# Post-processing of a fused GNN attention and MoE kernel spread over one batch more

## The chip, the cores and the metric

One core of one Trainium2 chip. The metric is device time in microseconds of one execution; lower is better. Three executions of the kernel before took 482.56, 482.61 and 484.09 us.

## The reference, cut to what matters

`x` has 4096 rows of 128 numbers; `adj` is 4096 x 4096 int32 of zeros and ones.

```python
x = x + gnn(layernorm(x), adj, ...)     # attention over adj, then elu, proj, logmap0, sigmoid, expmap0
x = x + moe(layernorm(x)[None], ...)    # 8 experts, the best 2 of each row

# end of gnn
h_prime = softmax(where(adj > 0, e, MASK_FILL)) @ h
emb = proj(elu(h_prime), c)
out = expmap0(sigmoid(logmap0(emb, c)), c)

# moe
top_w, top_i = top_k(xf @ Wg + bg, 2)
top_w = softmax(top_w)
for e in range(E):
    h = gelu(xf @ W1[e] + b1[e])
    out = out + w_dense[:, e:e + 1] * (h @ W2[e] + b2[e])
```

`logmap0` and `proj` need roots and a log of the row's norm, `expmap0` a root and an exp: small chains of instructions on 4 numbers a partition.

## The kernel before, in words

**Attention stage.** The 4096 rows are 32 tiles of 128, and 4 tiles make a batch: 8 batches, 0 to 7. Of each batch 8 pieces of `adj`, 1 MB each, are loaded by SP into 4 buffers `raw` (L329, L366, L371); a load waits for the mask of the piece four before it. VectorE (DVE) turns a piece into `mask` (`make_mask`, L961). The first four pieces make half 0 of the sum over nodes, the others half 1; there is one `mask` buffer of 8 pieces, so pieces 0 to 3 of batch b+1 are written once half 0 of batch b has been multiplied, pieces 4 to 7 after half 1. TensorE (PE) multiplies (`attend`, L518, 64 matmuls a batch, 16 to a quarter of a batch).

**What follows attention, for one batch.**
1. ScalarE (ACT) evicts the sums (`evict`); PE turns them (`rows_of_sums`, L543); DVE copies and divides (`take`, `divide`).
2. elu: ACT's `elu_exp` (L758 to L762) and DVE's `elu` (L1193).
3. log: `square_y` (ACT, L767), `log_bounds` (DVE, L1198), `log_roots` (ACT L689, then DVE), `log_theta` (ACT), `log_scale` (DVE, L1211).
4. `sigmoid` (ACT, L771 to L779, with a table load ahead and one behind), which also sums squares.
5. exp: `exp_bound` (DVE, L1216), `exp_norm` (ACT), `exp_root` (DVE, L1221), `exp_of_norm` (ACT), `residual` (DVE, L1229 to L1240, into a tile `x1`).
6. LayerNorm: `square_x1` (ACT, L785 to L790, which also copies `x1` to `x`), `variance` (DVE, L1244), `deviation` (ACT), `norm_scale` (DVE), `normalise` (ACT, L798, into `xrow`).
7. Routing: `turn` (PE, L569), `copy_turned` (ACT, L748), `gate` (PE, L575), `choice1` (DVE, L1263 to L1274), `gate_exp` (ACT, L752), `choice2` (DVE, L1278 to L1288; its second half waits for `gate_exp`), `places` (PE, L583, waits for `both`, L1282), `place` (DVE, L1292 to L1302).
8. Dispatch: GpSimd (POOL) sends the rows of `xrow` to their experts' regions with 8 indirect DMAs a batch (L463), after a short instruction `still` (L454).

**What sets the order.** Each engine runs its instructions in the order in which they are written, and waits in that order. The functions `batch` of PE (L590), ACT (L825) and DVE (L1320) write these steps between each other by hand. While DVE makes the masks of batch b (pieces 4 to 7, then 0 to 3 of b+1), the engines work on elu and log and sigmoid of b-1, exp and LayerNorm of b-2, and routing of b-3. `c` below is b-1. In the middle (from batch 4 on) PE, ACT, DVE and POOL run loops of two batches. When attention is done, what is left follows in an order of its own.

**Expert stage.** When all rows have been dispatched (SP, L385 to L387), 72 tiles of rows go through the experts (L624 to L674), the results are sent back (L471), added to `x` and stored.

Of the kernel before, what the change touches and what calls it, by code (L numbers as in the profile page):

```python
# [16 lines left out]
P = 128  # L17
# [32 lines left out]
FIRST = 6  # L50
AHEAD = FIRST + RAWS
# [30 lines left out]
def gnn_moe_kernel(nc, x_rows, xT_in, adjT, wg_in, wgT_in, wa_in, waT_in, a2_in, gate_in, bg_in, w1_in, b1_in, w2_in, b2_in, out):  # L82
# [4 lines left out]
    with ExitStack() as ctx:  # L87
# [75 lines left out]
        ty = sb("ty", [P, GB, D])  # L163
# [20 lines left out]
        slot = sb("slot", [P, 2, TOP * GB], U32)  # L184
# [9 lines left out]
        still = sb("still", [P, 6])  # L194
# [75 lines left out]
        s_bas = sem("log_act_steps")  # L270
        s_bcs = sem("exp_act_steps")
        s_tt = sem("xl_turned")
# [10 lines left out]
        s_sc = [sem(f"rows_dispatched{i}") for i in range(2)]  # L283
# [3 lines left out]
        s_ec = sem("exp_dve_steps")  # L287
        s_ch = sem("choice_dve_steps")
# [23 lines left out]
        def _(sp):  # L312
# [72 lines left out]
            for i in range(2):  # L385
                sp.wait_ge(s_sc[i], 16 * TOP * GB * NB // 2)
# [31 lines left out]
        def _(pool):  # L418
# [37 lines left out]
            with pool.Fori(0, NB // 2) as o:  # L456
                for par in range(2):
                    pool.wait_ge(s_sl, 2 * o + par + 1)
                    pass_wait(par, s_sp)
                    for c in range(TOP):  # L460
                        for k in range(GB):
                            i = c * GB + k
                            pool.indirect_dma_start(disp, bass.IndirectOffsetOnAxis(slot[:, par, i:i + 1], axis=0),  # L463
                                                    xrow[:, par, k, c, :], None).then_inc(s_sc[par], 16)
            with pool.Fori(0, SLOTS // 4) as o:
                for j in range(4):
                    s = 4 * o + j
                    pool.wait_ge(s_ys, s + 1)
                    pool.wait_ge(s_yi, s + 1)
                    pass_wait(2 + j, s_yp)  # L470
                    pool.indirect_dma_start(planes, bass.IndirectOffsetOnAxis(yid[:, j:j + 1], axis=0),  # L471
                                            ys[:, j, :], None).then_inc(s_yo[j], 16)
# [3 lines left out]
        def _(pe):  # L476
# [80 lines left out]
            def spread_u():  # L557

                pe.wait_ge(s_ub, 1)
                mmul(ps[5][:, 128:256], ty[0:1, 1, :], ones[0:1, :], start=True, stop=True).then_inc(s_hp, 1)  # L560

            def sum_h():
                pe.wait_ge(s_ub, 2)
                mmul(ps[5][:, 256:384], ty[:, 0, :], vc[:, P:P + D], start=True, stop=True).then_inc(s_hp, 1)

            def turn(b, par):
                pe.wait_ge(s_xl, b + 1)
                for k in range(GB):
                    m = pe.transpose(ps[4][:, k * P:(k + 1) * P], xrow[:, par, k, 0, 0:D], ident[:])  # L569
                m.then_inc(s_tt, 1)  # L570
# [19 lines left out]
            def batch(b, par, route=True):  # L590
# [12 lines left out]
                attend(b, 1, par, 3 * Q, HALF)  # L603
# [6 lines left out]
            batch(1, 1, False)  # L610
            batch(2, 0, False)

            pe.wait_ge(s_gw, 32)
            batch(3, 1)
            with pe.Fori(2, NB // 2) as o:
                for par in range(2):
                    batch(2 * o + par, par)
# [60 lines left out]
        def _(act):  # L678
# [75 lines left out]
            def elu_exp(b, par, st):  # L754
# [5 lines left out]
                st.step(act.activation(ty[:], ta[:], ACT.Relu, scale=-1.0))  # L760
                act.activation(te[:, par], ty[:], ACT.Exp, scale=-1.0)
                act.activation(ta[:], ta[:], ACT.Relu).then_inc(s_e2, 1)  # L762

            def square_y(b):
                act.wait_ge(s_y1, b + 1)
                for k in range(GB):
                    m = act.activation(sqj[:, k, 0:DC], ty[:, k, 1:D], ACT.Square, accum_out=bv[:, 0, k:k + 1])  # L767
                m.then_inc(s_y2, 1)

            def sigmoid(b, par, st):  # L770
                act.preload_act_table_set("sigmoid_and_others")  # L771
                act.wait_ge(s_al2, b + 1)
                for k in range(GB):
                    st.did(act.activation(te[:, par, k, :], ty[:, k, :], ACT.Sigmoid, scale=bv[:, 8, k:k + 1]))
# [6 lines left out]
            def square_x1(b, par, st):  # L781

                act.wait_ge(s_x1, b + 1)
                for k in range(GB):
                    st.did(act.activation(x[:, bass.ds(GB * b + k, 1), :], x1[:, par, k:k + 1, :], ACT.Copy,  # L785
                                          accum_out=bv[:, 18, k:k + 1]))
                st.settle()
                st.step(act.activation(bv[:, 17, :], bv[:, 18, :], ACT.Copy, scale=-1.0 / D))
                for k in range(GB):
                    m = act.activation(junk[:, 0, k, :], x1[:, par, k, :], ACT.Square, bias=bv[:, 17, k:k + 1],  # L790
# [3 lines left out]
            def normalise(b, par):  # L794

                act.wait_ge(s_ns, b + 1)
                for k in range(GB):
                    m = act.activation(xrow[:, par, k, :, 0:D], x1[:, par, k:k + 1, :].to_broadcast([P, TOP, D]),  # L798
# [3 lines left out]
            BAS, BCS = 10, 7  # L802

            def log_steps(b):
                return Steps(act, s_bas, BAS * b)

            def exp_steps(b):
                return Steps(act, s_bcs, BCS * b)

            def log_roots(b, st):  # L810
                functions(st, s_r, 2 * b + 1, s_ra, *root(bv[:, 4:7, :], bv[:, 1:4, :]))
# [4 lines left out]
            def exp_norm(b, st):  # L816
                functions(st, s_rc, 2 * b + 1, s_rca, *root(bv[:, 11, :], bv[:, 10, :]))
# [4 lines left out]
            def deviation(b, st):  # L822
                functions(st, s_var, b + 1, s_varr, *root(bv[:, 20, :], bv[:, 19, :]))

            def batch(b, par, exp=True, route=True):  # L825


                lst, est = log_steps(b - 1), exp_steps(b - 2)
                evict(b - 1, 1 - par)
                if route:  # L830
                    copy_turned(b - 3)
                if exp:
                    exp_norm(b - 2, est)
                elu_exp(b - 1, 1 - par, lst)
                if exp:
                    exp_of_norm(b - 2)
                    square_x1(b - 2, par, est)
                square_y(b - 1)
                if route:
                    gate_exp(b - 3)  # L840
                log_roots(b - 1, lst)
                if exp:
                    deviation(b - 2, est)
                log_theta(b - 1)
                if exp:
                    normalise(b - 2, par)
                    assert est.n == BCS, est.n
                sigmoid(b - 1, 1 - par, lst)
                assert lst.n == BAS, lst.n

            batch(1, 1, exp=False, route=False)
            batch(2, 0, route=False)
            batch(3, 1)
            with act.Fori(2, NB // 2) as o:
                for par in range(2):
                    batch(2 * o + par, par)

            l, m, r = NB - 1, NB - 2, NB - 3
            lst, est, mst = log_steps(l), exp_steps(l), exp_steps(m)
            evict(l, l % 2)  # L860
            exp_norm(m, mst)
            exp_of_norm(m)
            copy_turned(r)
            elu_exp(l, l % 2, lst)
            gate_exp(r)
            square_y(l)
            log_roots(l, lst)
            log_theta(l)
            square_x1(m, m % 2, mst)
            deviation(m, mst)  # L870
            sigmoid(l, l % 2, lst)
            exp_norm(l, est)
            exp_of_norm(l)
            normalise(m, m % 2)
            square_x1(l, l % 2, est)
            deviation(l, est)
            gate_exp(m)
            normalise(l, l % 2)
# [52 lines left out]
        def _(v):  # L931
# [258 lines left out]
            def elu(b, par):  # L1190

                v.wait_ge(s_e2, b + 1)
                STT(out=ty[:], in0=te[:, par], scalar=-1.0, in1=ta[:], op0=ALU.add, op1=ALU.add).then_inc(s_y1, 1)  # L1193
# [33 lines left out]
            def residual(b, par, st):  # L1227
# [5 lines left out]
                if not (isinstance(b, int) and b < 2):  # L1233

                    v.wait_ge(s_xl, b - 1)
                for k in range(GB):
                    st.did(STT(out=x1[:, par, k:k + 1, 1:D], in0=te[:, par, k:k + 1, 1:D], scalar=bv[:, 15, k:k + 1],
                               in1=x[:, bass.ds(GB * b + k, 1), 1:D], op0=ALU.mult, op1=ALU.add))
                first = x[:, bass.ds(GB * b, GB), 0:1].rearrange("p t a -> p (t a)")
# [290 lines left out]
```

## Time and profile before

| | us |
|---|---|
| median of three executions | 482.61 |
| the profiled execution | 482.62 |
| its span | 480.9 |
| busy: PE, DVE, ACT, POOL | 330.4, 296.5, 274.9, 172.8 |

The span is the time between the first and the last instruction that the profile shows. In the page's rows "idle before, releaser" gives how long an engine waited and for whom. A row of the timeline has the start, the duration, engine, line, operation and count, and in brackets the idle time before it; a count over 1 means that equal instructions in a row are merged. Instructions on one engine overlap a little at their ends, so the distance between two starts is at times shorter than a duration.

### The profile page before, as it was taken

The page shows a single profiled execution, that of the slowest core. Times are in us where ns is not written, and L with a number is a line of the kernel's source. Part 1 is how long each engine was busy: PE and PEld are TensorE (multiplying, and loading weights), DVE is VectorE, ACT ScalarE, POOL GpSimd, SP SyncE. Part 2 cuts the span into 40 slices and gives each one's busy share as a digit, 9 for nine tenths or more (in the row PEclk, how much of TensorE's full clock was granted, in tenths as well). Part 3 has the DMA queues.
Part 4 walks back from the last instruction along what each step waited for, and adds up shares of the span by engine and source line. Part 5 has one row for each costly group of instructions (what it writes and reads, how often), then busy time and mean ns, then how long its engine had stood idle before and what let it go on. Part 6 is the DMA issues. An engine that isn't in the chain of part 4 may idle for free.

```text
span 480.9 us, 9557 instructions
## 1 busy us (share of the span) xinstructions
PE 330.4 (69%) x2149; PEld 289.8 (60%) x2149; DVE 296.5 (62%) x1180; ACT 274.9 (57%) x1018; POOL 172.8 (36%) x242
## 2 busy tenths in 40 slices
PE   1711999885959696986943022079999999999800
PEld 0611778663737464675832022079999999999800
DVE  0598917666685866777645355616666666666435
ACT  1253603546567476756576862048787788878700
POOL 5000000000008163442714417606666666667700
PEclk9975899987969879695986555569999999999955
DMA  3999877998979797989921001212222222222179
GB/s 98 362 396 394 288 325 280 371 403 296 395 244 389 268 365 309 325 336 319 323 106 39 28 18 51 84 45 68 69 77 66 76 67 66 66 66 77 46 224 311
DMA packets 40639, 97.79 MB, mean 203 GB/s; under 512 B 5922, under 2 KB 28704, under 8 KB 32160
## 3 DMA queue, kind: packets, MB, share of 16 engines
q1 hardware_dynamic: 36112, 87.94, 51.5%
q0 software_dynamic: 4496, 9.52, 5.4%
q8 instruction: 10, 0.16, 0.1%
q14 instruction: 21, 0.17, 0.1%
HBM read 85.29 MB, written 12.14 MB: 203 GB/s over the span
## 4 chain that ended last, share of the span: by engine, by line
issue 48%; PE 29%; POOL 17%; SPq 2%; DMA 2%; DVE 0%; POOLq 0%
POOL disp L463 15%; PE ps L639 14%; PE ps L648 13%; SPq L409 2%; PE ps L630 2%; DMA yplane<-planes 1%; DMA disp<-xrow,slot 0%; DMA planes<-ys,yid 0%; POOL still L454 0%; DMA xs<-disp 0%; POOLq L87 0%; POOL spare L425 0%; SPq L390 0%; POOL pad L426 0%; DVE x L1491 0%
## 5 line engine op out<-in xcount | busy, mean ns | idle before, releaser
L527 PE MATMUL ps<-mask,g 128*128 128x512 f32 x448 | 127.8, 444 | 11.3 <-issue 5.7
L527 PEld LDWEIGHTS ps<-mask,g 128*128 128x128 f32 x448 | 93.5, 215 | 35.0 <-issue 8.8
L454 POOL TENSOR_TENSOR still<-nhalf 128x1 f32<-128x1 f32 x80 | 20.4, 255 | 251.5 <-DVE slot L1302 206.3
L889 ACT ACTIVATE hT<-ps,b1c 128x128 f32<-128x128 f32 x288 | 81.8, 375 | 2.5 <-PE ps L639 2.2
L966 DVE TENSOR_SCALAR mask<-raw 128x2048 fp32r<-128x2048 int32 x64 | 77.3, 1222 | 5.1 <-DMA raw<-in_adjT 4.6
L463 POOL DMA_INDIRECT disp<-xrow,slot x64 | 73.3, 1146 | 18.3 <-issue 18.0
L639 PE MATMUL ps<-xsT,w1c 128*128 128x128 f32 x576 | 78.4, 280 | 0.0
L471 POOL DMA_INDIRECT planes<-ys,yid x72 | 72.9, 1013 | 13.7 <-issue 13.3
L648 PE MATMUL ps<-w2c,hT 128*128 128x128 f32 x576 | 75.8, 275 | 0.0
L639 PEld LDWEIGHTS ps<-xsT,w1c 128*128 128x128 f32 x576 | 72.1, 197 | 0.1
L648 PEld LDWEIGHTS ps<-w2c,hT 128*128 128x128 f32 x576 | 69.9, 192 | 0.0
L1448 DVE TENSOR_SCALAR w1c<-w 128x512 f32 x72 | 31.4, 436 | 46.1 <-issue 32.9
L899 ACT ACTIVATE ys<-ya,xs 128x128 f32<-128x128 f32 x72 | 29.5, 410 | 24.4 <-DVE ya L1463 23.4
L1454 DVE TENSOR_SCALAR w2c<-w 128x512 f32 x72 | 32.3, 449 | 8.5 <-PE ps L648 7.8
L630 PE MATMUL ps<-ident,xs 128*128 128x128 f32 x72 | 20.3, 282 | 18.8 <-DMA xs<-disp 18.8
L905 ACT ACTIVATE xsT<-ps 128x128 f32<-128x128 f32 x72 | 21.8, 303 | 19.1 <-PE ps L630 19.1
L689 ACT ACTIVATE bv<-bv 128x4 f32<-128x4 f32 (+1 forms) x40 | 8.1, 202 | 33.5 <-DVE bv L1206 24.6
L583 PE MATMUL ps<-both,ltri 128*128 128x8 bf16 x32 | 3.4, 173 | 30.8 <-DVE both L1282 30.8
L758 ACT ACTIVATE ta<-tk,bv 128x128 f32<-128x128 f32 x32 | 10.2, 391 | 24.7 <-DVE bv L1188 24.7
L583 PEld LDWEIGHTS ps<-both,ltri 128*128 128x128 bf16 x32 | 2.7, 104 | 33.2 <-DVE both L1282 33.2
L1463 DVE TENSOR_TENSOR ya<-ps,b2c 128x128 f32<-128x128 f32 x72 | 20.3, 282 | 3.5 <-PE ps L648 3.5
L630 PEld LDWEIGHTS ps<-ident,xs 128*128 128x128 f32 x72 | 10.6, 147 | 19.1 <-issue 17.9
(224 smaller groups left out, 502.2 us busy)
## 6 DMA issues: line engine op xcount, KB each, us to landing
raw<-in_adjT SPq DMA_DIRECT2D x64, 1024.0 KB, 7.3
xs<-disp SPq DMA_DIRECT2D x72, 65.0 KB, 1.8
w<-in_w SPq DMA_DIRECT2D x2, 2048.0 KB, 9.3
yplane<-planes SPq DMA_DIRECT2D x16, 256.0 KB, 4.4
x<-in_x_rows SPq DMA_DIRECT2D x4, 512.0 KB, 10.9
xT<-in_xT SPq DMA_DIRECT2D x4, 512.0 KB, 11.4
out<-x SPq DMA_DIRECT2D x8, 256.0 KB, 4.3
planes<-ys,yid POOLq DMA_INDIRECT x72
```

The costliest lines, as they stand in the source:

```text
L463: pool.indirect_dma_start(disp, bass.IndirectOffsetOnAxis(slot[:, par, i:i + 1], axis=0), xrow[:, par, k, c, :], None).then_inc(s_sc[par], 16)
L471: pool.indirect_dma_start(planes, bass.IndirectOffsetOnAxis(yid[:, j:j + 1], axis=0), ys[:, j, :], None).then_inc(s_yo[j], 16)
L527: m = mmul(ps[par][:], g[:, k, HALF * h + a, :], edges[:, a], start=(h == 0 and a == 0 and k == 0), stop=(h == 1 and a == HALF - 1 and k = ...
L630: pe.transpose(ps[(4, 7)[j % 2]][:, 0:P], xs[:, j, 0:D], ident[:]).then_inc(s_T, 1)
L639: m = mmul(ps[j % 4][:, k * P:(k + 1) * P], w1c[:, j % 4, k * P:(k + 1) * P], xsT[:, j % 4, :], start=True, stop=True)
L648: m = mmul(ps[5 + j % 2][:, 0:D], hT[:, j % 4, k * P:(k + 1) * P], w2c[:, j % 4, k * P:(k + 1) * P], start=(k == 0), stop=(k == HK - 1))
L889: m = act.activation(hT[:, j % 4, k * P:(k + 1) * P], ps[j % 4][:, k * P:(k + 1) * P], ACT.Gelu, bias=b1c[:, j % 4, k:k + 1])
L899: act.activation(ys[:, j % 4, :], ya[:, j % 2, :], ACT.Copy, scale=xs[:, j, D:D + 1]).then_inc(s_ys, 1)
L905: act.activation(xsT[:, j % 4, :], ps[(4, 7)[j % 2]][:, 0:P], ACT.Copy).then_inc(s_Tc, 1)
L966: TS(mask[:, q, :], raw[:, q % RAWS, :], 0, None, ALU.is_gt).then_inc(s_mask, 1)
L1448: TS(w1c[:, j % 4, :], w1[:, bass.ds(e * H, H)], 1.0, None, ALU.mult)
L1454: TS(w2c[:, j % 4, :], w2[:, bass.ds(e * H, H)], 1.0, None, ALU.mult)
```

## The change

With c = b-1 for the batch whose attention has just ended: the log of c stays; sigmoid and exp are those of c-1, LayerNorm of c-2, routing of c-3 (before: sigmoid of c, exp and LayerNorm of c-1, routing of c-2). `ty` gets two buffers, `xrow` and `slot` three instead of two. `residual` writes to `x` in place, `x1` is gone, and the copies of `square_x1` go to a scratch tile `junk`. The loops of PE, ACT, DVE and POOL over batches are written out. When attention is done, four routings are left instead of three.

```diff
+XR = 3
...
-        xrow = at("xrow", [P, 2, GB, TOP, ROW], F32, SCR)
-        te = at("te", [P, 2, GB, D], F32, SCR + 8320)
-        x1 = at("x1", [P, 2, GB, D], F32, SCR + 12416)
+        xrow = at("xrow", [P, XR, GB, TOP, ROW], F32, SCR)
+        te = at("te", [P, 2, GB, D], F32, SCR + 12480)
...
-        ty = sb("ty", [P, GB, D])
+        ty = sb("ty", [P, 2, GB, D])
...
# sync
-            for i in range(2):
-                sp.wait_ge(s_sc[i], 16 * TOP * GB * NB // 2)
+            for i in range(XR):
+                sp.wait_ge(s_sc[i], 16 * TOP * GB * len(range(i, NB, XR)))
...
# tensor: batch(b), c = b - 1
-                attend(b, 0, par, 0, Q, wait_sums=not (isinstance(b, int) and b < 2))
-                if route:
-                    turn(b - 3, 1 - par)
-                attend(b, 0, par, Q, 2 * Q)
-                rows_of_sums(b - 1, 1 - par)
-                attend(b, 0, par, 2 * Q, HALF)
-                if route:
-                    gate(b - 3)
-                attend(b, 1, par, 0, 3 * Q)
-                if route:
-                    places(b - 3)
-                attend(b, 1, par, 3 * Q, HALF)
+                attend(b, 0, par, 0, Q, wait_sums=b >= 2)
+                rows_of_sums(c, 1 - par)
+                if c >= 3:
+                    turn(c - 3)
+                attend(b, 0, par, Q, 3 * Q)
+                if c >= 3:
+                    gate(c - 3)
+                attend(b, 0, par, 3 * Q, HALF)
+                attend(b, 1, par, 0, 2 * Q)
+                if c >= 3:
+                    places(c - 3)
+                attend(b, 1, par, 2 * Q, HALF)
...
-            for b in (NB - 3, NB - 2, NB - 1):
-                turn(b, b % 2)
+            for b in range(NB - 4, NB):
+                turn(b)
                 gate(b)
                 places(b)
...
# scalar
+            def batch(c):
+                evict(c, c % 2)
+                if c >= 2:
+                    square_x1(c - 2)
+                if c >= 3:
+                    copy_turned(c - 3)
+                elu_exp(c)
+                if c >= 2:
+                    deviation(c - 2)
+                square_y(c)
+                if c >= 2:
+                    normalise(c - 2)
+                log_roots(c)
+                if c >= 1:
+                    sigmoid(c - 1)
+                if c >= 3:
+                    gate_exp(c - 3)
+                log_theta(c)
+                if c >= 1:
+                    exp_norm(c - 1)
+                    exp_of_norm(c - 1)
+
+            for c in range(NB):
+                batch(c)
+            l, m, n = NB - 1, NB - 2, NB - 3
+            square_x1(m)
+            deviation(m)
+            sigmoid(l)
+            copy_turned(n)
+            normalise(m)
+            exp_norm(l)
             exp_of_norm(l)
+            gate_exp(n)
+            square_x1(l)
+            deviation(l)
+            copy_turned(m)
             gate_exp(m)
+            normalise(l)
+            copy_turned(l)
             gate_exp(l)
...
# vector
+            def batch(b):
+                c = b - 1
...
+                if b < NB:
+                    make_mask(b, 4)
+                    make_mask(b, 5)
+                take(c)
+                divide(c, elu_steps(c))
+                if c >= 2:
+                    variance(c - 2)
+                if b < NB:
+                    make_mask(b, 6)
+                elu(c)
+                if c >= 2:
+                    norm_scale(c - 2)
+                if b < NB:
+                    make_mask(b, 7)
+                if c >= 3:
+                    choice1(c - 3, cst)
+                log_bounds(c, lst)
+                if b < NB - 1:
+                    make_mask(b + 1, 0)
+                if c >= 3:
+                    choice2(c - 3, cst)
+                log_roots(c, lst)
+                if b < NB - 1:
+                    make_mask(b + 1, 1)
+                    make_mask(b + 1, 2)
+                if c >= 1:
+                    exp_bound(c - 1)
+                if c >= 3:
+                    place(c - 3)
+                log_scale(c)
+                if b < NB - 1:
+                    make_mask(b + 1, 3)
+                if c >= 1:
+                    exp_root(c - 1, est)
+                    residual(c - 1, est)
...
+            for b in range(1, NB + 1):
+                batch(b)
+            l, m, n = NB - 1, NB - 2, NB - 3
...
             variance(m)
+            norm_scale(m)
             exp_bound(l)
             exp_root(l, est)
+            choice1(n, nch)
+            residual(l, est)
+            choice2(n, nch)
+            place(n)
             variance(l)
+            norm_scale(l)
+            choice1(m, mch)
+            choice2(m, mch)
+            place(m)
+            choice1(l, lch)
+            choice2(l, lch)
+            place(l)
```

## Rows read from the trace of the kernel before

**Rows 1.** The profile's page, part 4: shares of the span in the last-ending chain.
```profile
POOL disp L463 15%; PE ps L639 14%; PE ps L648 13%; SPq L409 2%; PE ps L630 2%; DMA yplane<-planes 1%; DMA disp<-xrow,slot 0%; DMA planes<-ys,yid 0%; POOL still L454 0%; DMA xs<-disp 0%; POOLq L87 0%; POOL spare L425 0%; SPq L390 0%; POOL pad L426 0%; DVE x L1491 0%
```

**Rows 2.** Windows: length, busy us of PE, PEld, DVE, ACT, POOL; PEclk, DMA, GB/s.
```profile
89.00:115.60 26.60, 17.91 (x72) 13.87 (x73) 16.71 (x47) 15.02 (x58) 0.00 (x0) 0.88 0.92 360
...
169.90:197.20 27.30, 21.51 (x99) 16.74 (x99) 19.58 (x73) 17.32 (x62) 11.54 (x9) 0.81 0.89 330
...
249.50:311.40 61.90, 11.61 (x86) 9.87 (x86) 32.97 (x181) 31.38 (x106) 32.44 (x36) 0.55 0.14 44
```

**Rows 3.** Timeline of DVE: a mask of batch 2, U(4), and one steady batch.
```profile
91.11 1.23 DVE L966 TENSOR_SCALAR mask<-raw 128x2048 fp32r<-128x2048 int32 x1 [1.94 <-DMA raw<-in_adjT]
...
143.59 2.37 DVE L966 TENSOR_SCALAR mask<-raw 128x2048 fp32r<-128x2048 int32 x2
...
174.62 0.17 DVE L1216 TENSOR_SCALAR bv<-bv 128x4 f32<-128x4 f32 x1 [1.55 <-ACT vec L777]
...
177.81 0.43 DVE L1176 COPY tk<-ps 128x258 f32<-128x258 f32 x1 [1.89 <-PE ps L548]
...
179.73 0.18 DVE L1188 RECIPROCAL bv<-tk 128x4 f32<-128x4 f32 x1
...
183.17 0.69 DVE L1193 SCALAR_TENSOR_TENSOR ty<-te,ta 128x512 f32<-128x512 f32 x1 [1.45 <-ACT ta L762]
...
185.58 0.18 DVE L1263 TENSOR_TENSOR lg<-ps,bgb 128x32 f32<-128x32 f32 x1
...
186.97 1.23 DVE L966 TENSOR_SCALAR mask<-raw 128x2048 fp32r<-128x2048 int32 x1
189.03 0.17 DVE L1244 TENSOR_SCALAR bv<-bv 128x4 f32<-128x4 f32 x1 [0.84 <-ACT vec L790]
190.20 0.17 DVE L1198 TENSOR_SCALAR bv<-bv 128x4 f32<-128x4 f32 x1 [0.99 <-ACT sqj L767]
```

**Rows 4.** Timeline of ACT in the same batch.
```profile
168.62 2.06 ACT L798 ACTIVATE xrow<-x,bv 128x256 f32<-128x256 f32 x4
170.71 1.28 ACT L771 ACT_TABLE_LOAD   x1
...
175.90 0.60 ACT L744 ACTIVATE oT<-ps 128x512 f32<-128x512 f32 x1
...
179.94 1.28 ACT L758 ACTIVATE ta<-tk,bv 128x128 f32<-128x128 f32 x4 [2.53 <-DVE bv L1188]
...
182.97 0.19 ACT L689 ACTIVATE bv<-bv 128x4 f32<-128x4 f32 x1
185.80 0.31 ACT L785 ACTIVATE x<-x 128x128 f32 x1 [2.64 <-DVE x L1240]
...
188.91 0.29 ACT L767 ACTIVATE sqj<-ty 128x127 bf16<-128x127 f32 x1
...
190.68 0.21 ACT L689 ACTIVATE bv<-bv 128x12 f32<-128x12 f32 x1 [0.42 <-DVE bv L1200]
```

**Rows 5.** Timeline of PE: after an idle in batch 3, a steady batch, the drain.
```profile
115.60 3.75 PE L527 MATMUL ps<-mask,g 128*128 128x512 f32 x8 [5.72 <-issue]
...
119.55 2.11 PE L527 MATMUL ps<-mask,g 128*128 128x512 f32 x8
...
192.40 0.19 PE L583 MATMUL ps<-both,ltri 128*128 128x8 bf16 x1 [4.70 <-DVE both L1282]
...
192.80 3.76 PE L527 MATMUL ps<-mask,g 128*128 128x512 f32 x8
197.18 3.78 PE L527 MATMUL ps<-mask,g 128*128 128x512 f32 x8 [0.62 <-DVE mask L966]
...
255.97 2.09 PE L548 MATMUL ps<-wpost,oT 128*128 128x129 f32 x8 [6.48 <-ACT oT L744]
```

**Rows 6.** Timeline of POOL: the instruction ahead of the last two dispatches.
```profile
288.83 0.19 POOL L454 TENSOR_TENSOR still<-nhalf 128x1 f32<-128x1 f32 x1 [9.65 <-DVE slot L1302]
...
299.12 0.20 POOL L454 TENSOR_TENSOR still<-nhalf 128x1 f32<-128x1 f32 x1
```

More of the change, by code:

```diff
@@ L282, in gnn_moe_kernel @@
         s_spare = sem("spare_rows_out")
[L283 removed]
+        s_sc = [sem(f"rows_dispatched{i}") for i in range(XR)]
         s_pd = sem("padding_rows_out")
@@ L609, in _ @@
             sum_h()
-            batch(1, 1, False)
-            batch(2, 0, False)
             pe.wait_ge(s_gw, 32)
[L614 to L617, printed above, removed]
+            for b in range(1, NB):
+                batch(b)
             rows_of_sums(NB - 1, 1)
-            for b in (NB - 3, NB - 2, NB - 1):
-                turn(b, b % 2)
+            for b in range(NB - 4, NB):
+                turn(b)
                 gate(b)
@@ L825, in batch @@
[L825 to L872, printed above, removed]
+            def deviation(b):
+                functions(Steps(act, s_bln, BLN * b + 5), s_var, b + 1, s_varr, *root(bv[:, 20, :], bv[:, 19, :]))
+            def batch(c):
[19 more added lines that the diff above has]
+                    exp_of_norm(c - 1)
@@ L1315, in choice_steps, with batch @@
                 return Steps(v, s_ch, CHO * b)
[L1317 to L1339 removed]
+            def batch(b):
+                c = b - 1
+                lst = log_steps(c)
+                if c >= 1:
+                    est = exp_steps(c - 1)
+                if c >= 3:
+                    cst = choice_steps(c - 3)
+                if b < NB:
[16 more added lines that the diff above has]
+                if b < NB - 1:
@@ L1352, in batch @@
-                log_roots(b - 1, lst)
-                if ahead:
-                    make_mask(b + 1, 3)
-                log_scale(b - 1)
-                if route:
-                    place(b - 3, 1 - par, place_steps(b - 3))
-                assert lst.n == EB and (not exp or est.n == EC) and (not route or cst.n == CHO)
+                    make_mask(b + 1, 2)
+                if c >= 1:
+                    exp_bound(c - 1)
+                if c >= 3:
+                    place(c - 3)
+                log_scale(c)
@@ L1369, in _ @@
             v.wait_ge(s_const, 2)
-            batch(1, 1, exp=False, route=False)
-            batch(2, 0, route=False)
-            batch(3, 1)
-            with v.Fori(2, NB // 2 - 1) as o:
-                for par in range(2):
-                    batch(2 * o + par, par)
-            batch(NB - 2, 0)
-            batch(NB - 1, 1, ahead=False)
-            l, m, r = NB - 1, NB - 2, NB - 3
-            lst, est, mst = log_steps(l), exp_steps(l), exp_steps(m)
-            rch, mch, lch = choice_steps(r), choice_steps(m), choice_steps(l)
-            exp_bound(m)
-            exp_root(m, mst)
-            take(l)
-            divide(l, elu_steps(l))
-            residual(m, m % 2, mst)
-            choice1(r, r % 2, rch)
-            elu(l, l % 2)
-            choice2(r, r % 2, rch)
-            log_bounds(l, lst)
-            log_roots(l, lst)
-            log_scale(l)
-            place(r, r % 2, place_steps(r))
+            for b in range(1, NB + 1):
+                batch(b)
+            l, m, n = NB - 1, NB - 2, NB - 3
+            est = exp_steps(l)
+            nch, mch, lch = choice_steps(n), choice_steps(m), choice_steps(l)
             variance(m)
-            norm_scale(m, m % 2, mst)
+            norm_scale(m)
             exp_bound(l)
             exp_root(l, est)
-            residual(l, l % 2, est)
-            copy_turned(m)
-            choice1(m, m % 2, mch)
+            choice1(n, nch)
+            residual(l, est)
+            choice2(n, nch)
+            place(n)
             variance(l)
-            choice2(m, m % 2, mch)
-            norm_scale(l, l % 2, est)
-            place(m, m % 2, place_steps(m))
-            copy_turned(l)
-            choice1(l, l % 2, lch)
-            choice2(l, l % 2, lch)
-            place(l, l % 2, place_steps(l))
+            norm_scale(l)
[5 more added lines that the diff above has]
+            place(l)
             v.wait_ge(s_sl, NB)
```

164 lines of the change are left out of this document (67 added, 97 removed).

## The prediction

> **What bounds the kernel now.** First the chain that ended last [rows 1]: the dispatch on POOL (L463) and, behind it, the expert matmuls. The expert stage starts when the last dispatched row has landed and is untouched by the change, so the question is when POOL ends its eighth dispatch. By batch [rows 2]: an attention batch takes 27.3 us and no engine is full (PE 21.5, DVE 19.6, ACT 17.3 busy, DMA 0.89), and after the last attention matmul some 60 us follow in which PE and DMA are nearly idle.
>
> What makes 27.3 us? DVE's rows of one steady batch [rows 3] show five idles, 1.55, 1.89, 1.45, 0.84 and 0.99, 6.7 in sum, all of them put down to ACT or, at L1176, to PE, which had waited for ACT's eviction. So DVE has 27.2 - 6.7 = 20.5 us of work, and the period is a loop of hand-overs: sigmoid (ACT), then eviction, take, elu, log, log_scale (DVE), then sigmoid again. ACT's rows [rows 4] show the eviction at 175.90 behind the sigmoid that began at 170.71, although PE had ended that batch's last matmuls 6.5 us earlier (the next batch's end at 192.80 + 3.76 = 196.6, [rows 5], one period on). PE waits too: 4.70 us for `both` of choice2, after which its matmuls run at half clock [rows 5].
>
> DMA bounds only the second batch: its masks wait for raw data at 91.11 [rows 3], with DMA at 0.92 in that stretch [rows 2].
>
> **The change part by part.** I replay the new order by hand with the durations of these rows. U(b) is when DVE starts the mask of piece 4 of batch b; before, U(4) = 143.6 [rows 3].
>
> *Up to U(4).* Batches 1 and 2 lose the sigmoid between the log and log_scale, but masks still come as fast as DMA brings them: the second batch's fourth piece at 91.1 as before. From there: two masks that DMA spaces, take at 95.0, 1.9 to the end of divide and 3.4 to elu (the rows for these are below), 2.0 to log_bounds, 0.9 to ACT's sigmoid(0), 5.2 for it, 0.4 to log_scale, then a mask 1.1, exp_root 0.9 and residual 1.8: U(3) = 112.7, or 113.3 if PE, idle before the second half of batch 2, is slow there. I take 113. Batch 3 has no routing yet: take about 2.7 after U(3); 1.9 from take to the end of divide (177.81 to 179.73 in [rows 3]); 3.4 to elu (179.73 to 183.17); then 13.9 to its end, which is set by ACT (square_y and normalise, log roots 0.5, sigmoid 5.2 from 170.71 to 175.90 in [rows 4], log_theta) and closed by a mask, exp_root and residual on DVE. U(4) = 113 + 21.9 = 134.9, 8.7 earlier than before, but with one routing less done.
>
> *The steady batch.* DVE's work stays 20.5. Four of the five idles go, because what they waited for is now a batch older. Two are new:
> - elu. From divide to elu is 3.44 [rows 3] whatever the order; between them now stand one mask of 1.23, variance 0.08 and 0.09 of divide's own issue. Idle 2.0 (before 1.45, with exp_root also in between).
> - choice2. It needs gate_exp(c-3), and ACT's new order puts gate_exp behind log_roots(c) and sigmoid(c-1). log_roots cannot begin before DVE's log_bounds(c). So: log_bounds to ACT's roots 0.48 (190.20 to 190.68 in [rows 3, 4]), roots 0.45, sigmoid with its two table loads 5.19, gate_exp and hand-over 0.29, in sum 6.4 us; DVE fills 2.1 of it (log_bounds 0.35, one mask 1.15, choice2 as far as `both` 0.56). Idle 4.3. Behind the waiting instruction stand the roots of the log, two masks, place, log_scale, the third mask, exp_root and residual: all the rest of the batch. ACT's log_theta and exp_norm wait for that in turn, and PE for the mask.
>
> Period 20.5 + 2.0 + 4.3 = 26.8, plus s, the lateness of take. PE now finishes attention early in the period and idles some 4 to 6 us until the mask of piece 3, which DVE makes 2.6 us before U. What the clock does then is unknown. At full speed the sums are there before DVE asks (s = 0). At half clock eight matmuls take 3.6 and rows_of_sums 2.2 instead of 1.2 (2.09 at 255.97 in [rows 5]), so take comes 3.2 after U instead of 2.3: s = 0.95. The trace has both: after the idle before 115.60 eight matmuls were slow and the next fast, after the one before 192.40 sixteen were slow [rows 5]. I take half, 0.5, for batches 5, 6 and 7, and 0 for 4, whose PE idles are short; ends 0 and 0.95 each.
>
> The Trainium skill (TensorE: Matmul & The Clock Gate, Part 1) says that the slow clock is the default, that activity releases it, and that the point where a run of matmuls gets fast varies because the hardware's counting does not begin with the work; by that rule either end of s may come in any batch.
>
> U(7) = 134.9 + 3 x 26.8 + 1.0 = 216.3. Batch 7 makes no masks ahead: three after the wait go (3.4), the one under the wait only lengthens it. U(8) = U(7) + 23.3 + 0.5 = 240.1. DMA does not bind: its 0.89 of 27.3 is 24.3 us of transfers a batch [rows 2], less than 26.8, and in this order a piece is needed 7 us or more after its load can start.
>
> *The last batches.* Batch 8 (no masks) ends 22.2 after U(8). Its length is ACT's chain: square_x1 3.1 (185.80 to 188.91), copy_turned 0.5, elu_exp 3.0 (179.94 to 182.97), elu to the end of normalise about 4, roots, sigmoid 5.2, gate_exp: choice2 goes on at 16.9; then DVE's roots, place, exp_root and residual, 5.3. Now place(4) is made at its end; place(5) comes after one more chain: square_x1(6) 3.3, variance and deviation 0.8, sigmoid(7) 5.2, copy_turned 0.5, normalise(6) 2.1 (168.62 in [rows 4]), exp_norm and exp_root 1.4, then choice1 1.4 (185.58 to 186.97 in [rows 3]), residual 1.8, choice2 with PE's places 1.3, place and POOL's start 1.1: 18.8. place(6) and place(7) follow after 8.0 and 15.6, faster than POOL takes them: a dispatch lasts 10.3 (288.83 to 299.12 in [rows 6]). So POOL runs three dispatches in a row: its end is U(8) + 22.2 + 18.8 + 30.9 = U(8) + 71.9 = 312.0. Before, the last of them began at 299.12 and so lasted to 309.4. The change costs **+2.6 us** here: the early gain of 8.7 is paid back by the extra batch of routing in the drain, where nothing hides it.
>
> *The rest.* The in-place residual takes away no instruction: square_x1 still runs its four copies for their sums, into a scratch tile in place of x: 0 (bounds -0.1 and +0.1 a batch; ACT has slack there except in the drain). The third row buffer relaxes place's and norm_scale's waits on a dispatch that had long landed: 0. The second y tile is what lets sigmoid(c-1) run after elu(c): it has no duration of its own. One more semaphore wait on SP at the end hides under POOL. Straight-line code in place of the two-batch loops: 0, since batches 1 to 3 are straight already and their hand-overs have the same lengths.
>
> Sum against the profiled execution, 482.62 (the median of the three runs is 482.61, so the two may be taken as one): 482.6 + 2.6 = **485.2 us**. About 0.3%, or 1.45 us, is what a measurement of this kernel can tell from no change.
>
> **The rivals.**
> *A, no change.* PE's clock is full when it takes up the next batch, at U(b) - 2.6. It decides at the first eight matmuls of batches 5 to 8: if these take 2.1 each time and not 3.7, s is 0 throughout, the second batch ends up to 0.7 earlier, and POOL ends at 309.7 to 310.3: 483.2, within 0.3%. For it: 115.60, where only eight were slow. Against: every steady batch before, with 4.7 us idle, stayed slow for sixteen [rows 5]. 0.25.
> *B, faster, the change does not cost what its order says.* gate_exp is ready when choice2 asks, so the 4.3 us wait falls away in batches 4 to 7 and 6 us in batch 8. Periods of 22.5; 482.6 + 2.6 - 24.6 = 460.6. It would need sigmoid(c-1) on ACT to start before log_bounds(c); the order forbids it. 0.05.
> *C, faster in the drain.* The 0.3 us that stand between POOL's dispatch instructions go with its loop: 24 gaps of the last three dispatches, 7.2 us, 478.0. Against: the eight instructions of a batch stand in a straight row in the loop body already, and 10.3 us for eight holds inside one turn of the loop [rows 6]. 0.08.
> *D, slower still.* At half clock PE brings the logits late and choice1 waits 1.6 us in batches 5 to 7: 490. For it the 16 slow matmuls; against it the 2 us that PE has in hand at that point. 0.07, on the side of my forecast.
>
> **How the numbers follow.** The forecast itself, +0.9 to +4.0 for its unknown s and about 1 us for the start, holds 0.55. Faster is B and C, 0.13; within 0.3% is A, 0.25; slower is forecast and D, 0.62. The range runs from 480.5 to 489: it leaves out B, C and the end of D, under 0.2.
>
> **What would show it.** Right: DVE's longest wait in each batch from 4 on stands at choice2's add after gate_exp (4 to 4.5 us, 5 to 6 in the last two), one of 2 at elu, none left at exp_bound, variance or log_bounds; period 26.8 to 27.8; the mask of batch 4's piece 4 near 135; three dispatches on POOL without a pause, the first near 281, the last ending near 312; expert stage of the old length. Wrong: a period near 22.5, or DVE waiting for raw data; a POOL row of dispatches that begins before 277 or pauses; a start later than 138 for batch 4, or idles of "issue" in the straight-line code.

## The result and the profile after

The changed kernel took 487.03 us, the median of four executions (485.95 to 487.57), against 482.64 (482.56 to 484.09) for the kernel before on the same chip, 4.4 us slower. The ratio, here that of the means (3.9 us apart), is 1.0081, interval 1.0055 to 1.0107. The profiled execution took 485.95 with a span of 484.1; it is the shortest of the four, 3.3 us over the profiled execution of before. Line numbers from here on are those of the changed kernel.

Windows of the changed kernel: three steady batches, each from U(b), the mask of a batch's piece 4, to the next; then from the end of attention to the first expert load, and from there to the end of the span. Columns as in [rows 2].

```profile
135.30:162.10 26.80, 19.96 (x98) 15.85 (x97) 19.33 (x74) 17.57 (x61) 3.17 (x3) 0.90 0.83 326
162.10:189.10 27.00, 21.01 (x100) 16.71 (x100) 19.48 (x74) 17.56 (x61) 12.76 (x9) 0.88 0.86 329
189.10:216.50 27.40, 19.70 (x99) 15.89 (x98) 19.75 (x75) 17.70 (x62) 12.93 (x10) 0.87 0.84 334
234.90:316.40 81.50, 14.79 (x112) 12.65 (x112) 40.74 (x241) 38.71 (x135) 40.62 (x45) 0.54 0.13 41
316.40:484.10 167.70, 139.76 (x1224) 139.31 (x1224) 97.69 (x432) 112.27 (x432) 91.07 (x144) 0.91 0.32 95
```

The last two of these for the kernel before:

```profile
249.50:313.90 64.40, 11.61 (x86) 9.87 (x86) 32.97 (x181) 31.38 (x106) 32.44 (x36) 0.55 0.14 43
313.90:480.90 167.00, 139.57 (x1224) 139.01 (x1224) 98.50 (x432) 112.70 (x432) 88.99 (x144) 0.91 0.32 95
```

A batch is about as long as before (27.3 in [rows 2]), with nearly the same work on PE, DVE and ACT, and TensorE's granted clock is a little higher (0.87 to 0.90 against 0.81). Attention's last matmul ends at 234.9 instead of 249.5, 14.6 us earlier; but the stretch between it and the first expert load has grown from 64.4 (249.5 to 313.9) to 81.5. The expert stage takes 167.7, before 167.0.

What holds a batch at 27? The wait table of DVE in the first of these stretches (tile and line that waited, for whom, us in total, times, longest):

```profile
DVE bv L1262 <- ACT bv L750: 4.3, 1, 4.3
DVE ty L1173 <- ACT ta L761: 2.0, 1, 2.0
```

Two waits where [rows 3] have five, and nearly the same sum: 6.3 against 6.7. The longer one is new: choice2's add (L1262) waits for `gate_exp` (L750). DVE's timeline shows where it stands in each batch:

```profile
135.39 2.35 DVE L945 TENSOR_SCALAR mask<-raw 128x2048 fp32r<-128x2048 int32 x2
...
142.95 0.69 DVE L1173 SCALAR_TENSOR_TENSOR ty<-te,ta 128x512 f32<-128x512 f32 x1 [2.01 <-ACT ta L761]
...
148.93 0.19 DVE L1259 TENSOR_TENSOR both<-onehot 128x32 bf16<-128x32 f32 x1
153.45 0.17 DVE L1262 TENSOR_SCALAR bv<-bv 128x4 f32<-128x4 f32 x1 [4.33 <-ACT bv L750]
...
207.40 0.17 DVE L1262 TENSOR_SCALAR bv<-bv 128x4 f32<-128x4 f32 x1 [4.34 <-ACT bv L750]
...
216.24 2.36 DVE L945 TENSOR_SCALAR mask<-raw 128x2048 fp32r<-128x2048 int32 x2
218.82 0.43 DVE L1155 COPY tk<-ps 128x258 f32<-128x258 f32 x1 [0.22 <-PE ps L550]
...
234.62 0.17 DVE L1262 TENSOR_SCALAR bv<-bv 128x4 f32<-128x4 f32 x1 [5.48 <-ACT bv L750]
...
240.77 0.43 DVE L1155 COPY tk<-ps 128x258 f32<-128x258 f32 x1 [0.70 <-PE ps L550]
...
256.67 0.17 DVE L1262 TENSOR_SCALAR bv<-bv 128x4 f32<-128x4 f32 x1 [5.96 <-ACT bv L750]
```

The five waits (batch 5's, not shown, is 4.33 too) add up to 24.4 us. ACT's timeline of the first of them says why: the roots of the log, a table load, the sigmoid and its squares, a table load back, and only then a `gate_exp` of 0.21 us whose input, choice1's difference, DVE had written by 147.1, 6 us earlier.

```profile
147.45 0.21 ACT L687 ACTIVATE bv<-bv 128x12 f32<-128x12 f32 x1 [0.54 <-DVE bv L1180]
...
148.02 1.28 ACT L771 ACT_TABLE_LOAD   x1
149.31 1.28 ACT L774 ACTIVATE te<-ty,bv 128x128 f32<-128x128 f32 x4
...
151.92 1.28 ACT L779 ACT_TABLE_LOAD   x1
153.22 0.21 ACT L750 ACTIVATE bv<-bv 128x4 f32<-128x4 f32 x1
```

PE passes the wait on. In that batch it idles 4.21 us for a mask that DVE makes behind choice2; this stands in the place of the 4.70 at `places` in [rows 5]. PE's timeline, its first matmuls after that idle in three batches:

```profile
159.55 3.37 PE L529 MATMUL ps<-mask,g 128*128 128x512 f32 x8 [4.21 <-DVE mask L945]
162.71 1.42 PE L550 MATMUL ps<-wpost,oT 128*128 128x129 f32 x8
...
186.53 3.09 PE L529 MATMUL ps<-mask,g 128*128 128x512 f32 x8 [4.21 <-DVE mask L945]
...
213.67 3.78 PE L529 MATMUL ps<-mask,g 128*128 128x512 f32 x8 [5.99 <-DVE mask L945]
```

The end of the first part, in POOL's timeline (`still` opens each batch's eight dispatches):

```profile
237.27 0.19 POOL L457 TENSOR_TENSOR still<-nhalf 128x1 f32<-128x1 f32 x1 [9.59 <-DVE slot L1280]
259.32 0.19 POOL L457 TENSOR_TENSOR still<-nhalf 128x1 f32<-128x1 f32 x1 [11.84 <-DVE slot L1280]
280.92 0.19 POOL L457 TENSOR_TENSOR still<-nhalf 128x1 f32<-128x1 f32 x1 [11.37 <-DVE slot L1280]
291.16 0.20 POOL L457 TENSOR_TENSOR still<-nhalf 128x1 f32<-128x1 f32 x1
302.11 0.23 POOL L457 TENSOR_TENSOR still<-nhalf 128x1 f32<-128x1 f32 x1
...
311.61 0.97 POOL L465 DMA_INDIRECT disp<-xrow,slot  x1 [0.30 <-issue]
```

and POOL's last DMA in the kernel before:

```profile
309.08 1.00 POOL L463 DMA_INDIRECT disp<-xrow,slot  x1 [0.30 <-issue]
```

Three dispatches back to back end the part, and POOL's last DMA starts at 311.61, before at 309.08: 2.5 us later. The first expert load follows at 316.38, before at 313.94.

The page's chain, part 4, by line:

```profile
PE ps L637 14%; PE ps L646 13%; DVE mask L945 6%; POOL disp L465 5%; PE ps L541 3%; DMA raw<-in_adjT 3%; DMA x<-in_x_rows 2%; ACT ta L757 2%; SPq L412 2%; ACT te L774 2%; ACT L779 2%; ACT L771 2%; ACT vec L777 2%; PE ps L628 2%; DVE x L1216 1%
```

POOL's dispatches have 5% of it instead of the 15% in [rows 1], but the two shares can't be compared: before, 48% of the chain was "issue", time for which the profile names no releaser. The chain now goes back through the batches, and the four lines of the sigmoid block (L771 to L779) have 8% together.

### The profile page after: what moved, and what is told of

Same layout as the page of the kernel before. It is cut to its first block, busy times and chain, and to the rows that moved or that the text cites. A ratio compares the mean times of both kernels' runs of the same rounds, so it can differ in the third digit from the quotient of the medians.

```text
span 484.1 us, 9447 instructions
## 1 busy us (share of the span) xinstructions
PE 323.3 (67%) x2149; PEld 287.2 (59%) x2149; DVE 294.9 (61%) x1178; ACT 277.1 (57%) x1020; POOL 176.4 (36%) x242
## 4 chain that ended last, share of the span: by engine, by line
PE 36%; DVE 21%; ACT 18%; DMA 8%; issue 7%; POOL 5%; SPq 4%; DVEq 0%; POOLq 0%; ACTq 0%
PE ps L637 14%; PE ps L646 13%; DVE mask L945 6%; POOL disp L465 5%; PE ps L541 3%; DMA raw<-in_adjT 3%; DMA x<-in_x_rows 2%; ACT ta L757 2%; SPq L412 2%; ACT te L774 2%; ACT L779 2%; ACT L771 2%; ACT vec L777 2%; PE ps L628 2%; DVE x L1216 1%
## 5 line engine op out<-in xcount | busy, mean ns | idle before, releaser
L529 PE MATMUL ps<-mask,g 128*128 128x512 f32 x448 | 120.5, 426 | 31.5 <-DVE mask L945 31.5
L529 PEld LDWEIGHTS ps<-mask,g 128*128 128x128 f32 x448 | 89.7, 205 | 54.9 <-DVE mask L945 36.1
L457 POOL TENSOR_TENSOR still<-nhalf 128x1 f32<-128x1 f32 x80 | 21.9, 273 | 252.4 <-DVE slot L1280 207.3
L465 POOL DMA_INDIRECT disp<-xrow,slot x64 | 74.6, 1166 | 18.3 <-issue 18.3
L577 PE MATMUL ps<-gatew,xlT 128*128 128x8 f32 x64 | 10.5, 291 | 25.4 <-ACT xlT L746 25.4
L577 PEld LDWEIGHTS ps<-gatew,xlT 128*128 128x128 f32 x64 | 10.5, 242 | 27.3 <-ACT xlT L746 27.0
L541 PE MATMUL ps<-mask,g 128*128 128x512 f32 x64 | 16.9, 426 | 4.8 <-ACT g L726 4.8
```

The lines of the kernel that those rows point to most:

```text
L529: m = mmul(ps[par][:], g[:, k, HALF * h + a, :], edges[:, a], start=(h == 0 and a == 0 and k == 0), stop=(h == 1 and a == HALF - 1 and k = ...
L541: m = mmul(ps[0][:], g[:, k, HALF * h + a, :], edges[:, a], start=(h == 0 and a == 0 and k == 0), stop=(h == 1 and a == HALF - 1 and k == ...
```

## The experiments

Each ratio is to the kernel before, run on the same chip.

**1. `gate_exp` ahead of the sigmoid.** If choice2's wait is what eats the gain, moving one short ACT instruction must bring it back; if the period had another bound, nothing happens.

```diff
                 if c >= 2:
                     normalise(c - 2)
+                if c >= 3:
+                    gate_exp(c - 3)
                 log_roots(c)
                 if c >= 1:
                     sigmoid(c - 1)
-                if c >= 3:
-                    gate_exp(c - 3)
```

> The changed kernel with one instruction moved: ACT's gate_exp(c-3) before log_roots(c) instead of after sigmoid(c-1). Theory 'the wait is on the loop': choice2's idle of 4.33 us (5.5 and 6.0 in the last two batches) goes, the period falls from 26.9 to 22.5, in sum 24 us, about 462 us; 465 if DMA, with 23 us of transfers a batch, sets the last 0.7 of each period. Rival 'the place is taken by another wait' (DVE waits for raw data, or PE for its clock, and the period stays above 25.5): 478 or more. Rival 'only the drain counts': the attention batches get shorter but POOL still ends where it does, no change from 486.

Measured: 468.19 us (466.07 to 470.04), ratio 0.9693, interval 0.9657 to 0.973. DVE's timeline of this kernel:

```profile
181.37 0.42 DVE L1155 COPY tk<-ps 128x258 f32<-128x258 f32 x1
186.65 0.69 DVE L1173 SCALAR_TENSOR_TENSOR ty<-te,ta 128x512 f32<-128x512 f32 x1 [2.01 <-ACT ta L761]
...
218.62 0.17 DVE L1196 TENSOR_SCALAR bv<-bv 128x4 f32<-128x4 f32 x1 [2.64 <-ACT vec L777]
...
225.03 0.43 DVE L1155 COPY tk<-ps 128x258 f32<-128x258 f32 x1 [1.62 <-PE ps L550]
...
238.84 0.17 DVE L1196 TENSOR_SCALAR bv<-bv 128x4 f32<-128x4 f32 x1 [2.92 <-ACT vec L777]
```

In the batches with attention nothing waits at choice2 any more (in the last, 0.21), and elu follows elu at 141.75, 164.12, 186.65 and 209.36: periods of 22.4, 22.5 and 22.7, which is 20.5 of work and elu's 2.0. (In the third, one mask waited 1.16 us for raw data; elu's wait took that up and fell to 0.74.) So the wait is the cause. The gain of 0.0388 in the ratio (1.0081 to 0.9693, some 18.7 us) is less than the expected 24, and the time lies above both 462 and 465. The missing part is in the last two batches: without masks to make, DVE arrives at exp_bound (L1196) early and waits 2.64 and 2.92 there for the same sigmoid's squares, and 1.62 at take. The last dispatch begins at 283.44 instead of 302.11, 18.7 earlier: the start 1.2, the three periods 13.5, the last two batches 1.7 and 2.2, where 5.5 and 6.0 had been counted. The 1.2 arises ahead of the first batch that the edit touches, so it belongs to this execution and not to the edit.

**2. Loops written out, in the kernel before.** The change also unrolls; this does that alone. The edit on POOL, whose loop runs over all batches; PE, ACT and DVE have theirs from batch 4 on, and it is written out in the same way:

```diff
-            with pool.Fori(0, NB // 2) as o:
+            for o in range(NB // 2):
```

> The kernel before, with the loops over batches of PE, ACT, DVE and POOL written out as in the change and nothing else touched. My sum put this part of the change at 0: ratio to the kernel before between 0.998 and 1.002, dispatches on POOL still 10.3 us, steady period 27.2. Rival 'straight-line code costs': up to 4.4 us slower, which would then be the whole loss of the change. Rival 'loops cost': faster by 1 us or more.

Measured: 483.09 (482.01 to 484.87, twelve executions), ratio 0.999, interval 0.9971 to 1.001. The batches are 27.1 us apart, and a batch's dispatch with the next right behind it takes 10.29 (287.59 to 297.88), as in [rows 6]. The loops cost nothing that can be measured, so no part of the result is theirs, and rival C's 0.3 us gaps on POOL are not the loop's.

**3. The drain in another order.** Place(5) comes 21.6 us after place(4) (259.32, 280.92 above), a whole chain of another batch. Here the routing of the oldest batch is put ahead of the sigmoid of the youngest, on ACT and on DVE; nothing before the drain changes. ACT:

```diff
+            copy_turned(n)
             square_x1(m)
             deviation(m)
+            gate_exp(n)
             sigmoid(l)
-            copy_turned(n)
             normalise(m)
             exp_norm(l)
             exp_of_norm(l)
-            gate_exp(n)
-            square_x1(l)
-            deviation(l)
             copy_turned(m)
+            square_x1(l)
             gate_exp(m)
+            deviation(l)
             normalise(l)
```

> The changed kernel, with the order after attention changed alone: routing of batch 5 goes first (copy_turned before square_x1(6), its gate_exp before sigmoid(7), its choice ahead of exp_root(7)), and the gate_exp and choice of batch 6 go ahead of the deviation of batch 7. Theory 'the extra routing is paid in the drain': place(5) comes some 11 us earlier, POOL no longer runs its last three dispatches back to back from 281, and the expert stage starts 8 us earlier (limit: place(7)), 478 us. Rival 'the drain is set by POOL's eight dispatches or by the exp and norm of batch 7': less than 2 us.

Measured: 478.49 (477.35 to 479.51), ratio 0.9895, interval 0.9858 to 0.9931. POOL's timeline:

```profile
261.17 0.19 POOL L457 TENSOR_TENSOR still<-nhalf 128x1 f32<-128x1 f32 x1 [11.81 <-DVE slot L1280]
271.61 0.19 POOL L457 TENSOR_TENSOR still<-nhalf 128x1 f32<-128x1 f32 x1 [0.20 <-DVE slot L1280]
285.26 0.19 POOL L457 TENSOR_TENSOR still<-nhalf 128x1 f32<-128x1 f32 x1 [3.36 <-DVE slot L1280]
295.55 0.21 POOL L457 TENSOR_TENSOR still<-nhalf 128x1 f32<-128x1 f32 x1
```

Place(5) now comes 10.4 behind place(4), as soon as POOL is free. The last dispatch begins 6.6 earlier than in the changed kernel, though this execution reached place(4) 1.85 later: the new drain order is worth 8.4 us. The routing left over for the drain is thus a cost of its own, beside the period, and with it reordered the changed kernel is faster than the one before. How much a like reordering would give the kernel before, with three routings left over, was not run, so the 8.4 us are the worth of the order and not of the fourth routing alone.

**4. Both.** Experiments 1 and 3 in one kernel; if they are two separate costs, their gains add.

> Both edits of the two runs beside it. If the wait and the drain are separate terms their gains add: 24 + 8 = 32 us under the changed kernel, about 455 us. If the earlier end of attention only lets POOL's dispatches run into each other, the sum is less: 460 to 462.

Measured: 460.04 (459.56 to 460.96), ratio 0.9509, interval 0.9476 to 0.9542. From 1.0081 the two measured gains, 0.0388 and 0.0186, give 0.9507: they add. The expected 455 was too low by about the same 5 us by which experiment 1's gain had been overrated.

**5. The mask of piece 3 earlier.** PE's first matmuls after its idle decide how late take is (s in the prediction). If s makes the median longer than the profiled execution, making that mask before exp_bound and place must take it away.

```diff
                     make_mask(b + 1, 1)
                     make_mask(b + 1, 2)
+                    make_mask(b + 1, 3)
                 if c >= 1:
                     exp_bound(c - 1)
                 if c >= 3:
                     place(c - 3)
                 log_scale(c)
-                if b < NB - 1:
-                    make_mask(b + 1, 3)
```

> The changed kernel with DVE's mask of piece 3 of the next batch made before exp_bound and place instead of after them, so that PE takes up the next batch 1 us earlier. If the lateness of take (0 to 0.95 us a batch by PE's clock) is what is left over 26.8 in the period and what makes executions differ, it is gone: no idle at take in batches 5 to 7, period 26.8 each, 1 to 1.5 us under the changed kernel, about 485.7. If take's lateness is not the cause of the spread: no change from 487.

Measured: 485.96 (483.54 to 489.03, nine executions), ratio 1.0041, interval 1.0016 to 1.0066. DVE's timeline, a take and a mask of batch 6:

```profile
191.35 0.41 DVE L1155 COPY tk<-ps 128x258 f32<-128x258 f32 x1
...
198.13 1.46 DVE L945 TENSOR_SCALAR mask<-raw 128x2048 fp32r<-128x2048 int32 x1
```

Take's wait is gone (takes at 137.54, 164.28, 191.35 and 218.61, none with idle time), and the median is lower, but the interval overlaps with the changed kernel's and the executions lie no closer together. Nor are the periods the expected 26.8: the takes are 26.7, 27.1 and 27.3 apart with no wait at any of them. What is left over 26.8 stands elsewhere: the mask of piece 7 takes 1.39 and 1.46 us in batches 5 and 6 instead of 1.23, and in batch 6 a mask starts after 0.22 of idle. The changed kernel has the same (1.39, 1.45 and 0.21). In both of those batches POOL was sending a dispatch during that mask, and in batch 4 it was not; whether that is the reason was not tested. So take's lateness can be removed, it is not what makes the periods longer than 26.8 here, and whether it spreads the executions is not settled.

**6. More masks ahead, on top of 4.** The mask of piece 7 goes ahead of elu, under its 2.0 us wait, and the mask of piece 3 is moved as in 5.

```diff
                 if b < NB:
                     make_mask(b, 6)
+                    make_mask(b, 7)
                 elu(c)
                 if c >= 2:
                     norm_scale(c - 2)
-                if b < NB:
-                    make_mask(b, 7)
```

> The faster of the kernels so far (gate_exp first, drain reordered, 460.0) with the mask of piece 7 made ahead of elu, under the wait for elu_exp, and the mask of piece 3 ahead of exp_bound. If DVE's order still sets the period: elu's idle falls from 2.0 to 0.9, the period from 22.5 to 21.3 in four batches, 455.5. Rival 'DMA sets it now' (8.9 MB a batch took 23 us of transfers in the changed kernel): period 22 or more, DVE waits for raw data, 458 to 460.

Measured: 457.43 (455.6 to 458.68), ratio 0.9447, interval 0.9416 to 0.9478: the fastest kernel of this case, faster than the changed kernel and the one before. Windows of two of its batches:

```profile
138.00:181.90 43.90, 37.13 (x198) 28.47 (x197) 38.85 (x145) 34.76 (x123) 16.65 (x13) 1.00 1.00 401
```

and DVE's timeline there:

```profile
152.73 1.23 DVE L945 TENSOR_SCALAR mask<-raw 128x2048 fp32r<-128x2048 int32 x1 [0.56 <-DMA raw<-in_adjT]
...
163.72 1.23 DVE L945 TENSOR_SCALAR mask<-raw 128x2048 fp32r<-128x2048 int32 x1 [0.57 <-DMA raw<-in_adjT]
165.16 0.69 DVE L1173 SCALAR_TENSOR_TENSOR ty<-te,ta 128x512 f32<-128x512 f32 x1 [0.21 <-ACT ta L761]
```

Elu's wait shrinks to 0.9 or less in the steady batches, but waits for raw data appear, and DMA is busy throughout (1.00, 401 GB/s). The period is 21.8 to 22.2, from elu to elu, against 22.4 to 22.8 in 4, where some 1.2 of elu's wait had been expected to go: DMA has begun to bind, and the time lies between the two that were expected.

**7. The sigmoid back on its own batch, on top of 1.** This asks which part of the change would have paid. Here sigmoid(c) runs at the end of ACT's batch c, as in the kernel before ahead of the next eviction, while LayerNorm and routing keep their new places and `gate_exp` stands ahead of it all; the squares go to a third scratch tile.

```diff
                 log_roots(c)
-                if c >= 1:
-                    sigmoid(c - 1)
                 log_theta(c)
                 if c >= 1:
                     exp_norm(c - 1)
                     exp_of_norm(c - 1)
+                sigmoid(c)
...
             deviation(m)
-            sigmoid(l)
```

> gate_exp first (468.2), with the sigmoid put back to the batch whose log has just been taken, as in the kernel before: ACT runs sigmoid(c) after exp_of_norm(c-1) (its squares go to a third scratch tile). This undoes the lag of sigmoid and exp alone and keeps that of LayerNorm and routing. The eviction waits behind sigmoid again, take comes 5.9 after the batch's start instead of 2.3, period 25.8 instead of 22.5; in the drain sigmoid(7) no longer stands ahead of batch 5's routing, 5 us less. In sum 472 to 480. If the lag of sigmoid by itself is worth nothing, the period stays at 22.5 and the time falls to 463.

Measured: 480.26 (478.56 to 481.05), ratio 0.9929, interval 0.9903 to 0.9954. DVE's timeline (this kernel's lines are two lower there):

```profile
167.95 0.43 DVE L1153 COPY tk<-ps 128x258 f32<-128x258 f32 x1 [3.60 <-PE ps L550]
...
194.21 0.43 DVE L1153 COPY tk<-ps 128x258 f32<-128x258 f32 x1 [3.79 <-PE ps L550]
```

The wait at take is back, longer than in [rows 3], since the eviction stands behind the sigmoid again, and the period is 26.1 to 26.4 instead of 22.5; 25.8 had been expected, and the time is just above the expected 472 to 480. Against experiment 1 that is 0.0236 in the ratio, some 11 us, which the sigmoid's new place is worth in sum: at the last elu with attention this execution is 16.5 us behind (225.86 against 209.36), at the start of the last dispatch 12.3 (295.76 against 283.44), as its drain has one sigmoid less. The changed kernel, at 1.0081, got none of it, because `gate_exp` moved behind the same sigmoid.

## Why the prediction was right

**Sign and mechanism held, and the size within the range.** 485.2 was forecast, 487.03 is the median. The profiled execution gives +3.3 where the sum had +2.6; the medians, 4.4 apart, lie just above the +0.9 to +4.0 that the prediction gave for s and the start. That U(7), and with it what comes after, was met to 0.2 us is in part luck, as said below.

*Up to U(4).* Forecast 134.9, measured 135.4 (the masks at 135.39). Two terms missed and half cancel: the take that was put at 95.0 came at 95.97, since DMA spaced batch 2's masks by 2.5 us, and batch 3 took 21.4 instead of 21.9. The early gain on [rows 3] is 8.2 us where the sum had 8.7.

*The steady batch.* 20.5 of work, 2.0 at elu and 4.3 at choice2: measured 2.01 and 4.33, and a first period of 26.8. Four of the five idles of before were gone, as said, but for 0.22 at one take, and elu's had grown from 1.45 to 2.01; no engine's own work bounded the batch. U(7) was forecast at 216.3 and came at 216.24, by luck: U(4) was 0.5 late, the 1.0 that the sum had for s up to there did not occur, and the three periods (26.77, 26.95 and 27.13) are 0.45 over 26.8 for another reason, which the sum had not:

```profile
171.28 1.39 DVE L945 TENSOR_SCALAR mask<-raw 128x2048 fp32r<-128x2048 int32 x1
...
198.17 1.45 DVE L945 TENSOR_SCALAR mask<-raw 128x2048 fp32r<-128x2048 int32 x1
...
209.09 2.36 DVE L945 TENSOR_SCALAR mask<-raw 128x2048 fp32r<-128x2048 int32 x2 [0.21 <-DVE bv L1187]
```

*The term s*, put at 0.5 in batches 5 to 7, showed here as 0, 0 and 0.22 at take (and 0.70 in batch 8), with the eight matmuls at 3.37, 3.09 and 3.78 us, where full speed takes 2.07 and half speed 3.78. In the profiled execution of experiment 3, the same code up to the drain, take waited 0.56, 0.43 and 0.25 and elu's three periods together were 1.4 us longer (143.43 to 225.94, against 142.95 to 224.10). There the eight matmuls took 3.78 each time. So s differs from execution to execution, between the ends that the prediction gave. But its upper end, 0.95, was too high: eight matmuls at half speed went with waits of 0.22 to 0.56, since rows_of_sums behind them took 1.46 to 1.85 and not the 2.2 of the prediction. The Trainium skill (TensorE: Matmul & The Clock Gate, Part 1) says that the point where a run of matmuls gets fast varies from run to run; these two executions agree (3.37 and 3.78 us for the first eight matmuls of batch 5).

*The drain.* DVE's last row of residual closes batches 7 and 8:

```profile
239.92 0.15 DVE L1219 SCALAR_TENSOR_TENSOR x<-bv,x 128x4 f32<-128x4 f32 x1
...
261.98 0.15 DVE L1219 SCALAR_TENSOR_TENSOR x<-bv,x 128x4 f32<-128x4 f32 x1
```

U(8) was forecast at 240.1 and the end of batch 8 at 262.3: measured 240.1 and 262.1. The prediction has place(4) made at that end; POOL started on it at 259.32, since place stands ahead of exp_root and residual. This changes nothing in the sum, as POOL then idled 11.37 us until place(5), forecast at 281.1 and measured at 280.92. Then three dispatches without a pause, as said; the last DMA's start moved by 2.5 us and the first expert load by 2.4, where the sum had 2.6. Experiment 3 shows that the drain's length depends on its order.

*What the sum did not hold.* The profiled execution lost 0.9 us more behind the first expert load: 0.2 until the loads of `yplane`, 0.3 until the first store, 0.2 to the span's end and 0.1 outside the span. It was not pursued. The median's further 1.1 us over the profiled execution has the size by which s varies; that it is s was argued, and experiment 5 did not settle it.

**The rivals.** A (s always 0, 483.2) had its s in batches 5 and 6 of this execution, but neither its sign (eight matmuls in 2.1, measured 3.09 to 3.78) nor its time. B rightly named the condition, `gate_exp` ready when choice2 asks, and its absence; experiment 1 made it true. Its price was wrong: 24.6 us against some 18.7 (its own terms, four times 4.3 and 6, make only 23.2; the waits measured add up to 24.4), because the wait of the last two batches was taken as wholly removable while the next wait on the same sigmoid, at exp_bound, stood just behind it. C fell with experiment 2 and with the changed kernel's own dispatch (280.92 to 291.16, 10.24). D did not appear: DVE had no wait at choice1 in any batch with attention.

One sentence beside the sum was wrong too: 0.89 of a 27.3 us batch was taken as 24.3 us of transfers that a batch needs. Experiment 4 ran its steady batches in 22.4 to 22.8. That changed nothing in the forecast, but it would have denied rival B its period.

## What to carry to other kernels

When work is lagged by one more batch, go through each engine's queue for the short instruction that another engine waits for and see what long block now stands ahead of it: here 0.2 us of `gate_exp` behind a 5 us sigmoid cost 4.3 us a batch and hid all that the lag had gained. A lag also leaves one more batch of work for the drain, where nothing covers it, so price the drain and reorder it, oldest work first, along with the loop. And when a wait is priced for removal, look for the next wait on the same producer: at most the distance between the two is gained.

## What the runs showed of the hardware

A DMA share of 0.89 was no floor. In a batch of the kernel before it went with 330 GB/s, in 27.3 us 9.0 MB; in experiment 6 a share of 1.00 went with 401 GB/s, in 21.95 us 8.8 MB. Nearly the same bytes took less than the 24.3 us that 0.89 of 27.3 makes. Even a share of 0.99 went with no wait for raw data on DVE, in these two batches of experiment 4:

```profile
138.80:183.70 44.90, 37.37 (x199) 30.13 (x198) 38.56 (x145) 34.96 (x123) 18.12 (x13) 0.96 0.99 386
```

In experiment 6, with 1.00, DVE waited for raw data six times in four batches, 3.5 us in sum.

TensorE's granted clock, a mean over stretches at its two levels of 1.2 and 2.4 GHz, differed for the same matmuls: 0.81 in a steady batch of before, 0.87 to 0.90 after the change, 0.96 in experiment 4's and 1.00 in experiment 6's. It did not follow the length of the batches alone, which are as long after the change as before.
